# One more wait on VectorE: the far sum of a shell waits for d of the shell ahead

### What does this kernel compute?

```
def reference(x, adj, W):                        # x (8, 2048, 128), adj (2048, 2048), W (128, 128), all f32
    HW = einsum('bnf,fo->bno', x, W)
    S = relu((adj + adj.T) * 0.5)
    D = sum(S, axis=1)
    d = where(D > 0, D ** -0.5, 0)
    L = eye(2048) - d[:, None] * S * d[None, :]
    y = relu(einsum('nm,bmo->bno', L, HW))
    return layernorm(x + y, axis=-1)
```

### What does the change do?

For the shells after the first far one (k from 5 to 15) VectorE waits until GpSimd has made k values of d, that of tile k-1 the last, before it begins the far sum of shell k. Nothing else moves.

```
 
             def far_sums(k):
                 dve.wait_ge(shell_in[k][0], 16)
+                if k > OWN:
+
+                    dve.wait_ge(d_ready, k)
                 dve.tensor_tensor(far_row(k), far_row(k), tiles(k, k, k, True, T - k), ALU.add).then_inc(row_added, 1)
```

### What did one profiled run look like?

The page is one execution under the profiler, slowest core; times in us unless marked ns, Lnnn a source line. Parts: engine busy times, 40 slices in busy tenths (PEclk is TensorE's granted clock), DMA queues, the critical chain, the costliest instruction groups (busy, mean ns, idle before and its releaser), DMA issues.

```text
span 99.7 us, 1114 instructions; the slowest of 8 cores (97.9 to 99.7 us)
## 1 busy us (share of the span) xinstructions
PE 68.9 (69%) x328; PEld 52.8 (53%) x328; DVE 63.7 (64%) x134; ACT 57.0 (57%) x131; POOL 23.7 (24%) x33
## 2 busy tenths in 40 slices
PE   0030191199999699187669959699999999999100
PEld 0010190194554455056458848478888688899000
DVE  0040454944947829977776849879789703489980
ACT  5020059359398399659393945633587526338960
POOL 6100002002002030070606052244234200406550
PEclk9999999999999999999975999999999999999965
DMA  1989899998999899999999999999300000002025
GB/s 31 307 241 268 286 335 333 331 332 280 335 342 375 315 354 309 334 324 363 312 329 360 338 346 314 315 336 302 128 0 7 0 0 0 0 0 88 17 105 210
DMA packets 6052, 23.19 MB, mean 232 GB/s; under 512 B 672, under 2 KB 1312, under 8 KB 4896
## 3 DMA queue, kind: packets, MB, share of 16 engines
q1 hardware_dynamic: 6048, 23.14, 71.0%
HBM read 22.09 MB, written 1.05 MB: 232 GB/s over the span
## 4 chain that ended last, share of the span: by engine, by line
PE 22%; ACT 13%; DVE 12%; POOL 11%; issue 2%; POOLq 1%; DVEq 0%; ACTq 0%
PE psum L573 13%; POOL d L253 9%; PE psum L579 6%; ACT shells L322 6%; DVE V L464 5%; ACT xh L295 4%; PE psum L619 3%; POOL rstd L270 2%; DVE S_lo L392 2%; DVE shells L434 2%; ACT S_hi L307 1%; ACT far_sum L362 1%; DVE degree L454 1%; DVE stats L504 1%; POOLq L76 1%
## 5 line engine op out<-in xcount | busy, mean ns | idle before, releaser
L253 POOL TENSOR_TENSOR d<-degree,mhalf 128x1 f32<-128x1 f32 x16 | 15.9, 995 | 59.2 <-DVE degree L444 32.0
L573 PE MATMUL psum<-S_hi,xh 128*128 128x512 f32 (+1 forms) x60 | 22.6, 381 | 4.5 <-ACT xh L295 4.4
L573 PE MATMUL psum<-S_lo,xh 128*128 128x512 f32 (+1 forms) x60 | 21.1, 362 | 0.0
L540 PE MATMUL psum<-ident,far_sum 128*128 128x128 f32 x48 | 9.4, 354 | 10.7 <-DVE far_sum L421 10.7
L579 PE MATMUL psum<-S_hi,xl 128*128 128x512 f32 (+1 forms) x60 | 16.4, 360 | 0.0
L573 PEld LDWEIGHTS psum<-S_hi,xh 128*128 128x128 f32 x60 | 11.7, 196 | 7.1 <-issue 5.6
L566 PE MATMUL psum<-S_own,xd 128*128 128x512 f32 (+1 forms) x40 | 15.2, 527 | 0.0
L295 ACT ACTIVATE xh<-X,d 128x512 fp32r<-128x512 f32 x12 | 8.6, 721 | 11.3 <-POOL d L253 9.6
L335 ACT ACTIVATE psum<-psum 128x512 f32<-128x512 f32 x12 | 7.0, 582 | 13.5 <-PE psum L540 13.5
L540 PEld LDWEIGHTS psum<-ident,far_sum 128*128 128x128 f32 x48 | 7.4, 182 | 13.0 <-DVE far_sum L421 13.0
L399 DVE SCALAR_TENSOR_TENSOR xl<-X,d,xh 128x512 fp32r<-128x512 f32 x12 | 9.0, 750 | 6.9 <-ACT xh L295 6.9
(11 more groups left out here) (41 smaller groups left out, 69.4 us busy)
## 6 DMA issues: line engine op xcount, KB each, us to landing
shells<-in_adj SPq DMA_DIRECT2D x5, 1536.0 KB, 11.1
X<-in_x SPq DMA_DIRECT2D x16, 256.0 KB, 9.7
shells<-in_adj SPq DMA_DIRECT2D x1, 1408.0 KB, 13.9
shells<-in_adj SPq DMA_DIRECT2D x1, 1280.0 KB, 11.9
shells<-in_adj SPq DMA_DIRECT2D x1, 1152.0 KB, 8.1
shells<-in_adj SPq DMA_DIRECT2D x2, 512.0 KB, 6.4
shells<-in_adj SPq DMA_DIRECT2D x1, 1024.0 KB, 11.3
shells<-in_adj SPq DMA_DIRECT2D x1, 896.0 KB, 9.5
```

The source lines that it names most:

```text
L253: pool.tensor_tensor(d[:, k:k + 1], degree[:, k:k + 1], mhalf[:, 0:1], ALU.pow).then_inc(d_ready, 1)
L540: last = pe.transpose(in_psum(name)[:, cols(i)], source, ident[:, :])
L573: pe.matmul(Y[u], xh[:, n % XRING, b * F:(b + 1) * F], S[:, n, t0 * P:t1 * P], start=False, stop=False)
```

### How long did it take before?

| | before |
|---|---|
| median of 3 runs | 101.9 us (101.82 to 102.08) |
| profiled execution: its own time, span of its slowest core | 101.78 us, 99.7 us |
| spans of the 8 cores | 97.9 to 99.7 us |
| TensorE busy | 68.9 us (69%) |
| VectorE busy | 63.7 us (64%) |
| ScalarE busy | 57.0 us (57%) |
| GpSimd busy | 23.7 us (24%) |
| GpSimd power of a degree (L253) | 16 times, 15.9 us, mean 995 ns |
| far sum of a shell (L434) | 12 times, 12.2 us, mean 1016 ns |

### Faster or slower?

Run time went up by 1.9%.

The changed kernel takes 104.03 us (median of 4 runs, 103.47 to 104.71) against 101.99 us for the kernel before beside it (median of 4, 101.82 to 102.09): ratio 1.0193, 95% interval 1.0155 to 1.0232. It is slower, on the side that was forecast, but above the forecast range, which ended at 103.8 us.

A forecast was written before the change was run, and what follows sets the result against it. The prediction took a circle of VectorE, GpSimd and ScalarE, with TensorE idling, to bound the kernel between 42 and 67 us. Costs of 3.1 and 0.3 us less 2.2 us gave +1.2 us, forecast 103.1 us, range 102.1 to 103.8 us.

The forecast's parts named there:

- That a far sum holds the power on GpSimd: GpSimd's power beside VectorE's far sum: held until that sum is over, 1.73 us in shell 6 against 0.55 us.
- That the wait buys out the idle time ahead of xl in shells 5 to 8: VectorE, shells 5 to 8: 1.26 us of waiting for xh goes; each shell 0.57 us shorter, about 2.2 us for four.
- That it is pure cost from shell 12 on: VectorE from shell 12 on: no wait for xh to remove, so 4 x 0.77 = 3.1 us are added.
- the sum of +1.2 us: Degree of tile 15 on VectorE: 3.1 + 0.3 - 2.2 = 1.2 us later, with 0.3 us from shells 9 to 11.
- That the last xl hands it all to the end: TensorE at the chain's end: takes the last xl at once, only products without slack follow; the 1.2 us reach the end.
- That one core stands for all: Shells 5 to 15: unstated assumption, one set of profiled times used for the whole kernel without telling cores apart; no size.

### Why was the prediction right in its direction and wrong in its size?

**The main cause.** The kernel got 2.0 us slower because the wait starts VectorE's far sum (the TENSOR_TENSOR that the wait stands ahead of) some 0.82 us later in every shell from 5 to 15, behind GpSimd's power, which makes d. In shells 5 to 8 VectorE had stood idle for 1.25 to 1.28 us ahead of xl (L399), which waits for ScalarE's xh and so for d, and the wait pays by removing that; in shells 9 to 11 idle time made up for most of the delay; in shells 12 to 15 there was none to remove. Call the circle the time from the degree of tile 4 to the degree of tile 15 on VectorE: it changed by -2.09, +0.36 and +3.31 us in the three groups of shells, by +1.58 us in all. With the wait in shells 12 to 15 alone the kernel took 105.93 us against 102.07 us for the kernel before (ratio 1.0378); with it in shells 5 to 8 alone it took 99.9 us (ratio 0.9788). The mean of the longest span of a core grew by 1.5 us, which is the circle. The other 0.5 us of the time lie outside the span of every core, and their cause is open.

**That a far sum holds the power on GpSimd: right.** Beside a far sum the power took 1.2 to 1.9 us in shells 4 to 9 and ended some 0.41 us after it; behind the new wait every one took 0.55 to 0.57 us. The far sum written as SCALAR_TENSOR_TENSOR, with two inputs in SBUF as before, held it to the same 1.73 us, and the kernel took the same time (ratio 0.9998). The Trainium skill, "SBUF — State Buffer", section "Who interferes with whom", says that a VectorE instruction with two SBUF inputs contends with a GpSimd instruction that reads SBUF; by that rule the form makes no difference, and the run agrees.

**That the wait buys out the idle time ahead of xl in shells 5 to 8: right, a little too large.** Forecast were 0.57 us a shell, which is 2.3 us for four and was put at 2.2 us. The timelines show 0.51 to 0.53 us, 2.09 us for four.

**That it is pure cost from shell 12 on: right, and too small.** Forecast were 0.77 us a shell, with the far sum 0.96 us behind its degree. It begins 1.01 us behind it: between the end of the power at 48.19 us and the far sum at 48.30 us lie 0.11 us, where 0.06 us had been put for VectorE to start once the power is done, with no row named for it. The four late shells cost 0.83, 0.82, 0.83 and 0.83 us, 3.3 us instead of 3.1 us; the waits for the relu on ScalarE absorbed nothing there (0.26 us ahead of the degree of tile 12, before and after). Shells 9 to 11 cost 0.36 us instead of 0.3 us.

**The step that failed: the sum of +1.2 us, and that nothing else is added to it.** The circle grew by 1.58 us and not by 1.2 us: 0.11 us less won in shells 5 to 8, 0.06 us more lost in shells 9 to 11 and 0.21 us more in shells 12 to 15. The 0.05 us by which every start behind the wait had been set too early is the main reason. Added to the 101.99 us of the kernel before, 1.58 us give 103.6 us, still inside the forecast range. What took the time out of it, to 104.03 us, is a part that the prediction put at nothing: the time outside the longest span of a core, a mean of 1.85 us over 13 executions of the kernel before (1.74 to 2.07 us) and of 2.38 us over the 4 of the changed one (1.97, 2.07, 2.48 and 3.01 us). The kernel with the wait in shells 12 to 15 alone had it at 3.05 us in one execution of four; in the 18 executions of the three other kernels tried it was never above 2.09 us. Whether the change causes it, or it fell on these executions by chance, no trace here shows. The chance given to slower, 0.82, was fair.

**That the last xl hands it all to the end: right.** TensorE takes the last xl within 0.06 us of its end, before (79.78 and 79.84 us) and after (81.60 and 81.66 us), and the span ends 19.9 us behind that xl in both. TensorE idled for xh of tile 11 (0.87 us) and V of shell 14 (1.31 us), as forecast.

**That one core stands for all: right for the slowest core, though not for every core.** On cores 0 to 4 the circle went from 34.79 to 34.81 us up to 36.38 to 36.82 us. On cores 5, 6 and 7 it had been 33.93, 32.63 and 32.62 us, because their shells landed late in places and the power slipped in first. Core 7 before, VectorE in shell 7, and GpSimd's powers in shells 7 and 8:

```profile
51.97 0.28 DVE L454 TENSOR_SCALAR degree<-psum,row_part 128x1 f32<-128x1 f32 x1
52.59 1.36 DVE L434 TENSOR_TENSOR shells<-shells 128x1152 f32<-128x1152 f32 x1 [0.34 <-DMA shells<-in_adj]
53.86 0.75 DVE L399 SCALAR_TENSOR_TENSOR xl<-X,d,xh 128x512 fp32r<-128x512 f32 x1
54.52 1.22 DVE L464 SCALAR_TENSOR_TENSOR V<-shells,V 128x1024 f32<-128x1024 f32 x1
55.76 0.28 DVE L454 TENSOR_SCALAR degree<-psum,row_part 128x1 f32<-128x1 f32 x1
```

```profile
52.32 0.55 POOL L253 TENSOR_TENSOR d<-degree,mhalf 128x1 f32<-128x1 f32 x1 [3.14 <-DVE degree L454]
56.11 0.55 POOL L253 TENSOR_TENSOR d<-degree,mhalf 128x1 f32<-128x1 f32 x1 [3.24 <-DVE degree L454]
```

The power of shell 7 on core 3, the slowest core of the kernel before:

```profile
52.80 1.59 POOL L253 TENSOR_TENSOR d<-degree,mhalf 128x1 f32<-128x1 f32 x1 [3.14 <-DVE degree L454]
```

On core 7 the far sum waited 0.34 us for its load, the power took 0.55 us and not 1.59 us, and the shell took 3.79 us where core 3 took 4.60 us. Behind the new wait no core has this advantage: all take about 36.4 us or more, and the mean of the eight spans grew by 2.17 us in the profiled pair (98.84 to 101.01 us). But the time goes by the slowest core, and there the circle's change is the span's: +1.58 us beside +1.5 us here, and with the wait in shells 5 to 8 alone -2.1 us beside -2.2 us (means over the executions). With the wait in shells 12 to 15 alone it was +3.3 us beside +3.6 us; the 0.3 us between them stay without a cause. In the profiled pair the slowest span grew by 1.8 us, of which 0.24 us are a later degree of tile 4 on that core (42.72 us against 42.48 us). That is a difference between two executions: the new wait acts only behind this degree, and the profiled span before, 99.7 us, equals the shortest of the 13.

**Whether a wait for the whole power was needed: not asked in the prediction, and no.** With 0.35 us of other VectorE work ahead of each far sum, so that the power began 0.1 us ahead of it, the kernel took 99.38 us (ratio 0.9748): powers of 0.55 to 0.57 us beside far sums of the usual length (1.61 and 1.48 us), and the first two shells 1.1 us shorter each. Had a far sum not been free to run beside a power already begun, it would have been longer there. In those shells it was late by about 0.3 us (0.39 and 0.46 us behind its degree) and not by 0.82 us.

### What carries over to other kernels?

A wait that orders two engines pays only in those iterations that have idle time for it to remove: read the idle time ahead of the consumer for each iteration, multiply the wait's price by all iterations that will pay it, and confine it to those that gain; here the same line was worth -2.2 us in four shells and +3.9 us in four others, of which the circle shows -2.1 and +3.3 us. Where one engine holds another only if it began first, a few tenths of a microsecond of other work between the two can do more than a full wait. A profiled pair is one execution of each kernel: put the longest span of a core in every execution beside it, and look at what of the time lies outside all spans, before a difference is given to the change.

### What did the runs show of the hardware?

- Who begins first decided. A far sum under way held a power of 0.55 us until some 0.4 us after its own end (1.73 us beside a sum of 1.48 us). On core 5 of the kernel before, a far sum that had begun only 0.04 us earlier did so too:

```profile
47.15 1.49 DVE L434 TENSOR_TENSOR shells<-shells 128x1280 f32<-128x1280 f32 x1
```

```profile
47.19 1.86 POOL L253 TENSOR_TENSOR d<-degree,mhalf 128x1 f32<-128x1 f32 x1 [3.54 <-DVE degree L454]
```

- A power begun 0.09 us ahead of a far sum took 0.57 us, and the sum kept its 1.61 us. The Trainium skill, "SBUF — State Buffer", section "SBUF: two separate sides", has it that whichever instruction starts first gets the shared ports for its whole length and the other blocks. The order decides here too, but the second half was not seen: the far sum that came second was not made longer, and the measurement decides.
- A wait of VectorE for GpSimd cost 0.11 us from the end of the power to the start of the far sum (48.19 to 48.30 us).
- A late load could make a core faster: on core 7 of the kernel before, 0.34 us of waiting for a shell saved 0.8 us of that shell (3.79 us against 4.60 us), because it let the power go first.
